# Involution: tap weights in three strips of 32 partitions, and part of the tap sum on GpSimd

**Profile.** The page is one execution under the profiler, slowest core; times in us unless marked ns, Lnnn a source line. Parts: engine busy times, 40 slices in busy tenths (PEclk is TensorE's granted clock), DMA queues, the critical chain, the costliest instruction groups (busy, mean ns, idle before and its releaser), DMA issues. The chain is left out here.

```text
span 17426.8 us, 241397 instructions
## 1 busy us (share of the span) xinstructions
PE 7461.3 (43%) x88554; PEld 4136.0 (24%) x88554; DVE 7713.6 (44%) x12057; ACT 4721.6 (27%) x8158; POOL 9344.7 (54%) x9875
## 2 busy tenths in 40 slices
PE   0179821145122212247899999772122112212216
PEld 0123310123111101123455555331011111101115
DVE  9979566653111111156788888531111111111116
ACT  0123233322001101147656555641011101100104
POOL 0012477777777777770000100157777777777765
PEclk9589855567566656678899999976566556656658
DMA  1011221144222222244211111543222222222227
GB/s 48 0 48 46 66 59 20 20 103 126 57 55 62 62 51 59 61 123 147 68 47 49 49 47 46 159 114 69 51 59 62 58 53 61 62 55 55 62 64 230
DMA packets 945362, 1191.11 MB, mean 68 GB/s; under 512 B 370932, under 2 KB 586068, under 8 KB 925140
## 3 DMA queue, kind: packets, MB, share of 16 engines
q1 hardware_dynamic: 397108, 576.10, 10.4%
q10 hardware_dynamic: 225888, 444.68, 7.5%
q0 software_dynamic: 321600, 158.99, 7.2%
HBM read 655.68 MB, written 523.25 MB: 68 GB/s over the span
## 5 line engine op out<-in xcount | busy, mean ns | idle before, releaser
L1007 POOL DMA_INDIRECT g_got<-table,g_ring x8192 | 7747.1, 946 | 2518.0 <-issue 2487.2
L1310 DVE TENSOR_TENSOR g_z<-g_gs,g_wide 128x512 f32<-128x512 f32 x64 | 44.0, 688 | 5366.3 <-DMA g_gs<-rows 5366.3
L1048 PE MATMUL g_ffn<-g_xn,g_w 128*128 128x512 f32 x1024 | 557.8, 688 | 3969.8 <-ACT g_hid L1062 3942.7
L1048 PE MATMUL g0s_turn<-g_xn,g_w 128*128 128x512 f32 x1024 | 555.8, 687 | 2671.3 <-ACT g0s_ei L1062 2670.1
L1266 ACT ACTIVATE g_wide<-g_z 128x512 f32<-128x512 f32 x64 | 38.5, 601 | 6085.4 <-DVE g_z L1310 6085.4
L573 POOL DMA_INDIRECT m2b_got<-dst,k_blki x256 | 243.9, 953 | 2197.5 <-DVE m2b_le L585 2137.2
L1048 PEld LDWEIGHTS g_ffn<-g_xn,g_w 128*128 128x128 f32 x1024 | 190.8, 215 | 4290.8 <-ACT g_hid L1062 4195.9
L1048 PEld LDWEIGHTS g0s_turn<-g_xn,g_w 128*128 128x128 f32 x1024 | 189.9, 215 | 2991.0 <-ACT g0s_ei L1062 2923.1
L573 POOL DMA_INDIRECT cb_got<-dst,k_blki x256 | 251.4, 982 | 724.2 <-DVE cb_le L585 661.1
L953 POOL DMA_INDIRECT ad<-h_hs,k_start_row x512 | 501.5, 979 | 256.1 <-issue 147.3
L311 DVE TENSOR_TENSOR g0s_keys<-g0s_keys,g_wide 128x1024 f32<-128x1024 f32 (+1 forms) x354 | 460.2, 1300 | 356.2 <-ACT g_wide L449 356.2
(11 more groups left out here) (446 smaller groups left out, 19869.7 us busy)
## 6 DMA issues: line engine op xcount, KB each, us to landing
g_got<-table,g_ring POOLq DMA_INDIRECT x8192
ffn<-g_y ACTq DMA_DIRECT2D x128, 1024.0 KB, 4.9
g_yin<-ffn SPq DMA_DIRECT2D x128, 1024.0 KB, 6.6
rows<-g_got SPq DMA_DIRECT2D x512, 192.0 KB, 1.9
g_gs<-rows ACTq DMA_DIRECT2D x64, 1536.0 KB, 6.3
state<-g_out ACTq DMA_DIRECT2D x64, 1536.0 KB, 5.4
h_x<-x SPq DMA_DIRECT2D x128, 256.0 KB
xn<-h_xn ACTq DMA_DIRECT2D x128, 256.0 KB
```

The lines of the kernel that those rows point to most:

```text
L1007: pool.indirect_dma_start(self.got[:,par,k,:],None,self.table,bass.IndirectOffsetOnAxis(ap=self.ring[:,par,k:k+1].bitcast(u32),axis=0)).th ...
L1048: TE.matmul(self.hP[:,f,:],self.w1[:,e,f*P:f*P+P],self.xs[:,par,:],start=True,stop=True).then_inc(self.up,1)
```

**Starting point.**

| what | value |
|---|---|
| median of 3 runs | 17368.49 us |
| profiled execution: span | 17426.8 us |
| profiled execution: VectorE busy | 7713.6 us (44%) |
| profiled execution: TensorE busy | 7461.3 us (43%) |
| profiled execution: GpSimd busy | 9344.7 us (54%) |
| first multiplication by a tap weight (L815) starts | 1043.09 us |
| last tile's comparison (L585) starts | 1956.89 us |

**Reference program.**

```python
y = einsum('oc,bchw->bohw', w1, xn) + b1              # xn: the normed image
y = depthwise3x3(y, wd) + bd
w = (einsum('oc,bchw->bohw', w2, y) + b2).reshape(B, G, 3, 3, H, W)
for kh in range(3):
    for kw in range(3):                               # G=8 groups, 16 channels each
        out = out + xp[:, :, :, kh:kh+H, kw:kw+W] * w[:, :, kh, kw][:, :, None]
x = x + out
```

**Change tried.** The tap weights get 96 rows in place of 72, in three strips of 32 partitions, one strip for each kw: 24 rows are used in each and 8 are zero. The matmul that spreads a tap reads only the 32 partitions of its strip. Before, it read 128 partitions of `kern`, of which 72 held weights, and `kern` was cleared first. GpSimd adds the image and the products of the first four taps into `share`; VectorE still multiplies all nine, adds the products of the other five taps in four additions and then adds `share`. The loads of `Bounds` for tile i+2 are now issued by GpSimd behind its additions of tile i. The store of a tile waits for the last addition as before; the load of the next image but one waits for GpSimd's first addition.

```diff
-GK=72
+GK=96
+EARLY=4
+SUMS=9-EARLY
-        picks=r.sb("pick",[P,9,P])
+        picks=r.sb("pick",[GK,3,P])
-        kern=r.sb("kern",[P,2,T])
+        kern=r.sb("kern",[GK,2,T])
+        early=r.sb("early",[P,EARLY,T])
+        share=r.sb("share",[P,2,T])
...
# TensorE
+                            strip=slice(32*(k%3),32*(k%3)+32)
                             pe.wait_ge(times,i*9+k+1)
-                            nc.tensor.matmul(eP[k%3][:,:],picks[:,k,:],kern[:,par,:],...)
+                            nc.tensor.matmul(eP[k%3][:,:],picks[strip,k//3,:],kern[strip,par,:],...)
...
# VectorE
-            nc.vector.memset(kern[:,:,:],0.0)
...
-                        if k>=3: dve.wait_ge(summed,i*9+k-2)
-                        nc.vector.tensor_tensor(prod[:,k%3,:]...,eP[k%3]...,xn[ip]...,ALU.mult).then_inc(times,1)
+                        to=early[:,k,:] if k<EARLY else prod[:,(k-EARLY)%3,:]
+                        if k==EARLY and not first: dve.wait_ge(summed,i*SUMS)
+                        if k>=EARLY+3: dve.wait_ge(summed,i*SUMS+k-EARLY-2)
+                        nc.vector.tensor_tensor(to...,eP[k%3]...,xn[ip]...,ALU.mult).then_inc(times,1)
...
+                    def add_share():
+                        dve.wait_ge(shared,(i+1)*EARLY)
+                        dve.wait_ge(summed,i*SUMS+SUMS-1)
+                        nc.vector.tensor_tensor(acc[:,par,:],acc[:,par,:],share[:,par,:],ALU.add).then_inc(summed,1)
                     multiply(0)
                     for k in range(1,9):
                         multiply(k)
-                        add(k-1)
+                        if k-1>EARLY: add(k-1)
...
                     add(8)
+                    add_share()
...
# GpSimd
-        block.gpsimd(bounds.pool)
+            def add(b,j,ip,first=False):
+                for k in range(EARLY):
+                    pool.wait_ge(times,i*9+k+4)
+                    if k: pool.wait_ge(shared,i*EARLY+k)
+                    elif not first: pool.wait_ge(summed,(i-1)*SUMS)
+                    nc.gpsimd.tensor_tensor(share[:,par,:],share[:,par,:] if k else img[ip][:,j*T:(j+1)*T],early[:,k,:],ALU.add).then_inc(shared,1)
+            for b in range(B):
+                for j in range(TPI):
+                    add(b,j,b%2,i<2)
+                    if i+2<TILES: bounds.fetch(pool,i+2)
```

More of the change, by code:

```diff
@@ L562, in __init__, with pool, fetch @@
         self.fetched=r.pair("fetched")
-    def pool(self,pool):
+    def pool(self,pool,every=True):
         pool.iota(self.pid_i[:,:],pattern=[[1,P]],base=0,channel_multiplier=-1).then_inc(self.iotas,1)
         pool.iota(self.node_i[:,:],pattern=[[1,HI]],base=0,channel_multiplier=HI).then_inc(self.iotas,1)
[L566 to L573, removed]
+        for i in range(self.TURNS if every else 2): self.fetch(pool,i)
+    def fetch(self,pool,i):
+        par=i%2
+        if i>=2:
+            pool.wait_ge(self.compared,i-1)
+            pool.sem_inc(self.gate,1)
+        for k in range(self.FETCH):
+            c=i*self.FETCH+k
+            pool.indirect_dma_start(self.got[:,par,k,:],None,self.dst_dram,bass.IndirectOffsetOnAxis(ap=self.keep.blki[:,c:c+1],axis=0)).then_inc(self.fetched[par],16)
     def vector_start(self,dve):
@@ L661, in involution @@
         summed=r.sem("summed")
+        shared=r.sem("shared")
         edges=r.sem("edges")
@@ L690, in image @@
                     if more:
-                        sp.wait_ge(summed,i*9+1)
+                        sp.wait_ge(shared,i*EARLY+1)
                         load(b+2,j,ip)
-                    sp.wait_ge(summed,i*9+9)
+                    sp.wait_ge(summed,(i+1)*SUMS)
                     sp.dma_start(x_out[:,bass.ds(i*T,T)],acc[:,j%2,:]).then_inc(out.sems[j%2],16)
@@ L725, in spread @@
                         for k in range(row*3,row*3+3):
+                            strip=slice(32*(k%3),32*(k%3)+32)
                             pe.wait_ge(times,i*9+k+1)
-                            nc.tensor.matmul(eP[k%3][:,:],picks[:,k,:],kern[:,par,:],start=True,stop=True).then_inc(spreadk,1)
+                            nc.tensor.matmul(eP[k%3][:,:],picks[strip,k//3,:],kern[strip,par,:],start=True,stop=True).then_inc(spreadk,1)
                     biased.of(pe,b*TPI+j)
@@ L768, in add_bias @@
                 added.before(act,i,2)
-                nc.scalar.activation(kern[0:GK,par,:],kP[:,:],ACT.Identity,bias=bias[:,0:1]).then_inc(biased.sem,1)
+                nc.scalar.activation(kern[:,par,:],kP[:,:],ACT.Identity,bias=bias[:,0:1]).then_inc(biased.sem,1)
             def image(b,ip,more):
@@ L808, in weigh @@
                 def weigh(i,j,par,ip):
+                    first=isinstance(i,int) and i==0
                     out.done.before(dve,i,2)
@@ L812, in multiply @@
                         dve.wait_ge(spreadk,i*9+k+1)
-                        if k>=3: dve.wait_ge(summed,i*9+k-2)
-                        nc.vector.tensor_tensor(prod[:,k%3,:].rearrange("p (a b) -> p a b",b=W),eP[k%3][:,:].rearrange("p (a b) -> p a b",b=W),xn[ip][:,j*ROWS+kh:(j+1)*ROWS+kh,kw:kw+W],ALU.mult).then_inc(times,1)
+                        to=early[:,k,:] if k<EARLY else prod[:,(k-EARLY)%3,:]
+                        if k==EARLY and not first: dve.wait_ge(summed,i*SUMS)
+                        if k>=EARLY+3: dve.wait_ge(summed,i*SUMS+k-EARLY-2)
+                        nc.vector.tensor_tensor(to.rearrange("p (a b) -> p a b",b=W),eP[k%3][:,:].rearrange("p (a b) -> p a b",b=W),xn[ip][:,j*ROWS+kh:(j+1)*ROWS+kh,kw:kw+W],ALU.mult).then_inc(times,1)
                     def add(k):
-                        before=img[ip][:,j*T:(j+1)*T] if k==0 else acc[:,par,:]
+                        before=prod[:,0,:] if k==EARLY+1 else acc[:,par,:]
                         dve.wait_ge(times,i*9+k+4)
-                        if k: dve.wait_ge(summed,i*9+k)
-                        nc.vector.tensor_tensor(acc[:,par,:],before,prod[:,k%3,:],ALU.add).then_inc(summed,1)
+                        if k>EARLY+1: dve.wait_ge(summed,i*SUMS+k-EARLY-1)
+                        nc.vector.tensor_tensor(acc[:,par,:],before,prod[:,(k-EARLY)%3,:],ALU.add).then_inc(summed,1)
+                    def add_share():
+                        dve.wait_ge(shared,(i+1)*EARLY)
+                        dve.wait_ge(summed,i*SUMS+SUMS-1)
+                        nc.vector.tensor_tensor(acc[:,par,:],acc[:,par,:],share[:,par,:],ALU.add).then_inc(summed,1)
                     multiply(0)
@@ L833, in weigh @@
                     add(8)
-                    dve.wait_ge(summed,i*9+9)
+                    add_share()
+                    dve.wait_ge(summed,(i+1)*SUMS)
                     nc.vector.sem_inc(added.sem,1)
@@ L846, in _ @@
             bounds.vector_end(dve)
-        block.gpsimd(bounds.pool)
+        @block.gpsimd
+        def _(pool):
+            bounds.pool(pool,False)
+            def add(b,j,ip,first=False):
+                i=b*TPI+j
+                par=j%2
+                for k in range(EARLY):
[5 more added lines that the diff above has]
+                for j in range(TPI):
+                    i=b*TPI+j
+                    add(b,j,b%2,i<2)
+                    if i+2<TILES: bounds.fetch(pool,i+2)
 HW=24
@@ L2336, in laid_out @@
     a["cwd"]=tok(i["L0_conv_wd"][:,0].transpose(2,0,1).reshape(3*RED,3))
-    a["cw2"]=tok(np.tile(i["L0_conv_w2"].T,(3,1)))
+    strips=lambda v: np.pad(v.reshape(8,3,3,-1).transpose(2,1,0,3),((0,0),(0,1),(0,0),(0,0))).reshape(GK,-1)
+    a["cw2"]=tok(np.tile(strips(i["L0_conv_w2"]).T,(3,1)))
     a["cbd"]=col(i["L0_conv_bd"])
-    a["cb2"]=col(i["L0_conv_b2"])
+    a["cb2"]=tok(strips(i["L0_conv_b2"]))
     for l in range(2):
@@ L2367, in laid_out @@
     c["eye"]=np.eye(P,dtype=np.float32)
-    pick=np.zeros((P,9,P),np.float32)
-    for k in range(9):
-        for ch in range(P): pick[(ch//16)*9+k,k,ch]=1
+    pick=np.zeros((GK,3,P),np.float32)
+    for ch in range(P):
+        for kh in range(3):
+            for kw in range(3): pick[kw*32+kh*8+ch//16,kh,ch]=1
     c["pick"]=pick
```

**After the run.** Change in run time: +0.74%.

| kernel | median us | ratio to the kernel before, 95% interval |
|---|---|---|
| before | 17368.04 (4 runs) | |
| changed | 17499.90 (4 runs) | 1.0074 (1.006 to 1.0089) |

The change makes the kernel about 132 us slower. The profiled execution spans 17508.2 us. The loss lies in the involution: from the first tile's comparison to the last one's the trace of before has 1061.0 to 1956.9 us, 895.9 us for 63 tiles or 14.2 us each; the trace of after has 1061.7 to 2101.0 us, 1039.3 us or 16.5 us each. The two profiled spans differ by 81 us only, because the profiled execution of before took 63 us more behind the involution (15469.9 us against 15407.2).

A forecast was written before the change was run, and what follows sets the result against it. The prediction took a ring through GpSimd's loads and additions to bound most tiles, 14.6 us with SBUF disturbance. Losses of 54 and 13 us less a gain of 14 gave +53 us: 17422 us, range 17290 to 17480 us.

The forecast's parts named there:

- TensorE needs no more than before, less if the strips run beside each other: In each involution tile, TensorE's time was put as unchanged, or shorter if the strip matmuls run side by side.
- The strongest rival named: Involution: the engines don't disturb each other, 49 tiles gain 1.1 us, image starts 2; 17305 us; no chance of its own.
- the range's end at 17480 us: Upper end of the forecast for the whole kernel, 17290 to 17480 us.
- VectorE has 2.4 us less to do and would need 11.1 us alone: Per tile, four of VectorE's eighteen tap instructions go away, 2.4 us, so VectorE alone would need 11.1 us.
- GpSimd's four loads end 5.7 us after the comparison, and an addition takes 1.2 to 1.35 us: GpSimd's part of a tile: loads end 5.7 us after the comparison, then four additions take 5.2 us.
- The ring of 12.4 to 14.6 us: Per tile: comparison, GpSimd's loads and additions, VectorE's share addition, wait, next comparison; 12.4 us undisturbed, 14.6 us disturbed.
- GpSimd's and VectorE's additions from SBUF exclude each other: In each tile, about 0.6 us is put between each two GpSimd additions, making the tile 1.1 us longer than before.
- the forecast 53: Predicted net loss of the whole kernel in us, summed over its 64 tiles, giving 17422 us.
- The terms of the sum: 49 tiles lose 1.1 us each (54), eight of the last image 1.6 (13), seven at image starts gain 2 (14).
- the largest chance, 0.44: Whole kernel slower by over 0.2%: 0.44; against 0.34 for faster by over 0.2% and 0.22 for within 0.2%.
- The price behind that chance: Each tile's GpSimd and VectorE additions exclude each other: 4 x 0.55 us on 12.4, 1.1 us more than before.

**Why the prediction was wrong.**

17422 us was forecast, in a range of 17290 to 17480; the changed kernel took 17499.90 us where the one before took 17368.04.

With the strips undone and GpSimd's additions kept, the kernel took 17397.64 us, 0.31% above its kernel before; with the strips alone it took 17514.16 us, 0.96% above.

- **The step that failed: "TensorE needs no more than before, less if the strips run beside each other".** It left the time of the tile's other matmuls as it was. The strips do run beside each other (six passes in 1.13 us in place of 2.74), but afterwards the tap-weight matmul takes twice as long. The strongest rival named, 17305 us with engines that don't disturb each other, had the same hole, and so had the range's end at 17480 us.
- **VectorE has 2.4 us less to do and would need 11.1 us alone: right in the main.** Freed of four additions it waits 4.6 us a tile (3.17, 0.36 and 1.07 us) for TensorE, so nothing of it reaches the end. Without these waits the tile of 16.47 us is 11.9 us long.
- **GpSimd's four loads end 5.7 us after the comparison, and an addition takes 1.2 to 1.35 us: right.** The loads end 5.5 us after it, an addition takes 1.27 us. The ring of 12.4 to 14.6 us did not bind, because TensorE's was longer: GpSimd's last addition ended 4 us before VectorE took the share.
- **GpSimd's and VectorE's additions from SBUF exclude each other, which makes the ring 14.6 us long and the kernel 53 us slower: the exclusion is shown, but it isn't what made the changed kernel slow.** The strips alone cost 0.96%, and with GpSimd's additions on top the loss was 0.74%, so these added nothing that shows. In the changed kernel the overlap is small (VectorE's first addition 758 ns in the median). Where the clock is kept, with the strips undone, it is 1447 ns, and the kernel is 48 us above the one before. The Trainium skill, "SBUF — State Buffer", section "Who interferes with whom", says that a VectorE instruction with two SBUF inputs contends with a GpSimd instruction that reads SBUF, and that the shared port pair is an exclusive lock. That trace agrees: VectorE's addition that began 0.32 us into GpSimd's ended about 0.56 us after it.
- **That these 48 us lie near the forecast 53 is luck in good part.** The ring through GpSimd, from which the 53 were worked out, doesn't bind there either: GpSimd's four additions take 6.0 us and not 7.4, and they are done 1.3 us before VectorE adds the share. A tile of 14.36 us is set by VectorE, which waits 1.39 us for a spread and whose own additions are drawn out by 1.5 us in sum. The terms of the sum miss both ways: between the first and the last comparison, the 49 ordinary tiles lost 0.9 us each and not 1.1 (43.5 us, not 54), the seven at image starts gained 0.4 us each and not 2 (2.5 us, not 14), and the last seven lost 13.1 us in all, as forecast for eight. The two misses cancel. How much of it the exclusion alone costs wasn't tried.
- **Slower was given the largest chance, 0.44, and slower it was: for another reason.** The price behind that chance was the exclusion; the strips, put down as free or a gain, brought the loss.

What makes the clock fall was tested further. With the first three spreads of a tile alone over 96 rows and the other six in strips, the clock was 0.89 and the kernel 17399.96 us, with more idle time on TensorE (61 us in 500) than the changed kernel has (37 us). With useless 32-row matmuls in the gaps the idle time fell to 19 us and the clock stayed at 0.71. So at this place the rows of the spreads decide, and not recorded idle time; why the chip's clock goes by them stays open. The Trainium skill, "TensorE: Matmul & The Clock Gate", Part 1, says that the clock follows how busy the array has been. By these runs, busy can't be read as the busy time of the profile: with the strips alone TensorE is busy 471 us of 500, as before with 470, at a clock of 0.73 in place of 0.97.

**What to carry to other kernels.**

Before a spread or another small-K matmul is cut to fewer partitions, ask what runs behind it: when such matmuls are released one by one by another engine, packing gains nothing for them, and the clock can fall for the full matmuls that follow. Here even the six spreads that did run side by side brought no time (17399.96 us, against 17397.64 us with no strip at all). Read the granted clock in stretches shorter than a tile, beside the time of a matmul that the change doesn't touch (here 2.74 us against 5.43). Where GpSimd takes over additions of VectorE's, try to lay them beside VectorE's PSUM reads, which kept their 0.69 us, rather than beside its additions from SBUF, which didn't (no run here tries it), and count what stands ahead of them in GpSimd's own order.

**What the runs showed of the hardware.**

- Three 32-row matmuls in different strips, ready together, take 1.13 us for six f32 passes of 512 columns; full-height ones take 2.74 us. The Trainium skill, "TensorE: Matmul & The Clock Gate", Part 3, describes that side-by-side running of row tiles; this trace agrees.
- TensorE's granted clock fell from 1.00 to 0.53 in the stretch where 32-row spreads ran with almost no gap (1433 to 1435 us with the 32-row additions), and stayed at 1.00 over 96-row spreads with 0.20 to 0.49 us between them.
- A GpSimd addition of two 128x512 f32 operands takes 1.27 us. A VectorE addition from SBUF that meets it takes up to 2.2 us in place of 0.68, in the kernel with the strips undone; a VectorE product with one operand in PSUM (1451.53 us there) takes 0.69 us in the midst of GpSimd's additions.
